# Where chunk 1's x projection takes its weights, one z tile for two chunks, casts in 4096-byte packets, and casts and turns at other slots

**Profile.** How to read it: one execution, slowest core, us unless ns; L and a number is a source line. 1 busy time by engine, 2 the same in 40 slices (tenths; PEclk the granted TensorE clock), 3 DMA queues, 4 the chain that set the end, 5 groups by cost and what they waited for, 6 DMA issues and landing times.

```text
span 2393.9 us, 34770 instructions; the slowest of 8 cores (2358.7 to 2393.9 us)
## 1 busy us (share of the span) xinstructions
PE 1887.7 (79%) x9115; PEld 905.7 (38%) x9270; DVE 1865.2 (78%) x2048; ACT 1551.0 (65%) x2553; POOL 1317.9 (55%) x1118
## 2 busy tenths in 40 slices
PE   6457766773477787778899888888886989887998
PEld 3223333331233343334344444444443444443444
DVE  1588777995787676989979989987889999885352
ACT  3488789993566887878446677885345767442650
POOL 1367666873565555456666666666665666672000
PEclk9778888885688998889999999999998999998999
DMA  8989998779888764886966545545564364655443
GB/s 146 237 229 224 263 226 255 201 200 159 259 265 247 235 203 156 224 249 184 232 208 189 171 118 153 157 121 153 188 215 136 118 167 133 159 191 177 150 140 124
DMA packets 298126, 452.56 MB, mean 189 GB/s; under 512 B 157552, under 2 KB 201968, under 8 KB 297456
## 3 DMA queue, kind: packets, MB, share of 16 engines
q1 hardware_dynamic: 294640, 429.22, 60.0%
q0 software_dynamic: 3296, 21.10, 6.8%
HBM read 386.81 MB, written 82.44 MB: 196 GB/s over the span
## 4 chain that ended last, share of the span: by engine, by line
PE 39%; DVE 19%; DMA 13%; ACT 12%; issue 10%; DVEq 4%; SPq 3%; POOL 1%; ACTq 0%; POOLq 0%
DVE H_t L1416 12%; PE ps L1572 9%; PE ps L1598 6%; PE u_ps L1624 5%; ACT a_t L1057 4%; PE y_ps L1609 4%; PE ps L1500 3%; DMA xt<-x 3%; PE ps L1516 3%; DMA pf<-w_u 3%; PE ps L1584 3%; PE u_ps L1572 2%; ACT L1192 2%; DMA wdt_s<-w_dt 1%; ACT pf L1153 1%
## 5 line engine op out<-in xcount | busy, mean ns | idle before, releaser
L1018 POOL TENSOR_TENSOR hc<-H_t,Cb 128x512 bf16<-128x512 f32 x1024 | 1231.3, 1208 | 802.7 <-DVE H_t L1416 768.4
L1416 DVE TENSOR_TENSOR_SCAN H_t<-a_t,h_state,u_ps 128x512 f32<-128x512 f32 x1024 | 1253.8, 1263 | 100.6 <-PE u_ps L1624 68.8
L1057 ACT ACTIVATE a_t<-dtb,A_all 128x512 f32<-128x512 bf16 x1024 | 680.4, 713 | 165.5 <-DVE H_t L1416 165.1
L1624 PE MATMUL u_ps<-diag,wT 128*128 128x256 bf16 x2048 | 339.8, 293 | 259.6 <-DVE H_t L1416 258.5
L1572 PE MATMUL ps<-wF,xqF 128*128 128x512 fp8e4 x1736 | 430.2, 396 | 65.0 <-ACT gu L1125 39.5
L1624 PEld LDWEIGHTS u_ps<-diag,wT 128*128 128x128 bf16 x2048 | 200.4, 103 | 457.3 <-issue 361.9
L1609 PE MATMUL y_ps<-hc,ident 128*128 128x512 bf16 x935 | 310.6, 409 | 73.6 <-POOL hc L1018 39.9
L1572 PEld LDWEIGHTS ps<-wF,xqF 128*128 128x128 bf16 x1736 | 172.1, 101 | 268.1 <-issue 101.7
L1051 ACT COPY h_state<-H_t 128x2 f32<-128x2 f32 x384 | 72.1, 188 | 295.8 <-DVE H_t L1416 294.6
L1500 PE MATMUL ps<-xs,wF 128*128 128x512 bf16 x997 | 245.7, 389 | 3.9 <-ACT szev L1119 1.1
L1516 PE MATMUL ps<-xnF,wI 128*128 128x512 bf16 x749 | 198.6, 412 | 22.7 <-DMA wI<-win_s 15.9
(11 more groups left out here) (143 smaller groups left out, 1645.1 us busy)
## 6 DMA issues: line engine op xcount, KB each, us to landing
wF<-wq_s SPq DMA_DIRECT2D x192, 512.0 KB, 3.9
pf<-w_g SPq DMA_DIRECT2D x64, 512.0 KB, 6.9
pf<-w_u SPq DMA_DIRECT2D x64, 512.0 KB, 7.5
wF<-wout_s SPq DMA_DIRECT2D x64, 512.0 KB, 4.6
wF<-wdt_s SPq DMA_DIRECT2D x62, 512.0 KB, 5.3
wI<-win_s SPq DMA_DIRECT2D x112, 256.0 KB, 5.2
pf<-w_d SPq DMA_DIRECT2D x32, 512.0 KB, 5.1
xt<-x SPq DMA_DIRECT2D x28, 512.0 KB, 6.4
```

Source lines behind the costliest of these rows:

```text
L1018: gp.tensor_tensor(blk(hc, t % RC), blk(H_t, t % RH), blk(Cb, t % N), ALU.mult).then_inc(s_hc, 1)
L1057: sc.activation(blk(a_t, tau % RA), blk(dtb, k % 3), ACTF.Exp, scale=A_all[:, tau % SL:tau % SL + 1]).then_inc(s_exp, 1)
L1416: ve.tensor_tensor_scan(blk(H_t, tau % RH), blk(a_t, tau % RA), u_tile(tau), h_state[:, at:at + 1], ALU.mult, ALU.add).then_inc(s_scan, 1)
L1624: m = te.matmul(u_ps[:, at:at + 256], blk(wT[k % 3], b, 128), diag[:, dg:dg + 256], start=True, stop=True)
```

**Timings so far.**

- profiled execution, its own time: 2395.77 us
- span of its slowest core (core 6): 2393.9 us
- span of the cores: 2358.7 to 2393.9 us
- busy share PE / VectorE / ScalarE / GpSimd: 79% / 78% / 65% / 55%
- one scan: median 1265 ns, first at 73.3 us, last at 2164.2 us
- 0 to 160 us: DMA share, GB/s, granted clock: 0.91, 202, 0.82
- 160 to 220 us: 0.92, 242, 0.85
- 400 to 460 us: VectorE and ScalarE busy, DMA share: 47.40 and 53.57 of 60 us, 0.74
- 460 to 520 us: the same: 53.95 and 58.63 of 60 us, 0.76
- 540 to 606 us: the same: 31.27 and 18.69 of 66 us, 0.95
- 1250 to 1700 us: 229 scans, DMA share 0.54

**Reference program.**

```python
# x: (8, 2048, 1024); D_INNER 2048, STATE_SIZE 16, INNER 4096
xz = einsum('bld,ed->ble', layernorm(x), W_in)
x_ssm, z = split(xz, 2, axis=-1)
A = -exp(A_log)
B_mat, C_mat = x_ssm @ W_B.T, x_ssm @ W_C.T
dt = softplus(x_ssm @ W_dt.T + b_dt)
# for each time step
h = exp(min(dt_t[..., None] * A, 20)) * h + dt_t[..., None] * B_t[:, None, :] * x_t[..., None]
y_t = einsum('bdn,bn->bd', h, C_t)
#
y = (y + x_ssm * D) * silu(z)
x = x + (y @ W_out.T) * sigmoid(output_gate)
# feed-forward: activations rounded to 8 bit, weights to -1, 0, 1 times mean(abs(w))
h = layernorm(x)
x = x + bitlinear(silu(bitlinear(h, w_gate)) * bitlinear(h, w_up), w_down)
```

**Patch.** Chunk 1's x projection (16 tiles) moves from slots 48 to about 192 to slots 17 to 47 and multiplies by the weights in `wx0`; so `pf` is loaded from slot 48 on, and the 96 reading steps of chunk 0 lie in slots 54 to 252 (before: 18 to 252). The token tiles 4 to 7, which chunk 1's projection needs, are loaded at slots -34, -32, -10 and -8 (before: 1, 7, 13, 19). z of chunk 0 and of chunk 1 for one channel tile are computed in neighbouring slots from one tile of `wI`, which is loaded once. The casts of z lie at slots 4, 14 and 24 (before: 14, 70, 126), those of `w_out` at 212 and 228 (before: 244 and 256), and all casts into DRAM are written as rows of 4096 bytes dealt over 16. The transpose of chunk 2's tokens (`xnturn`) goes from slot 232 to 246.

```diff
--- before.py
+++ after.py
@@ -65,7 +65,12 @@
     xz = xz_parts(ch + 1) if ch + 1 < NCH else []
     ffn, nf = [], [0] * 16
     if ch == 0:
-        nx = [0, 0, 0] + [3] * 9 + [2, 2, 1, 0]
+        nx = [0] * 16
+        streams[1].extend(spread(17, 31, xz[:EC]))
+        streams[1].append((52, (("z", 1, 0), 0)))
+        for c in range(1, EC):
+            at = c * N if c % 2 else (c - 1) * N + 8
+            streams[1].extend([(at, (("z", 0, c), 0)), (at + 1, (("z", 1, c), 0))])
     else:
 
         nx = [0, 0, 3, 9, 2, 2, 2, 0, 2, 0, 2, 0, 2, 8, 0, 0]
@@ -87,8 +92,6 @@
             streams[0].extend(spread(t0 + c * N + 2, 6, items))
         more = xz[:nx[c]]
         xz = xz[nx[c]:]
-        if ch == 0 and c % 2 == 1:
-            more = [(("z", 0, j), 0) for j in (c, c + 1) if j < EC] + more
         if c == 13 and ch + 1 < NCH:
             more = more + [(("bc", ch + 1), s) for s in range(2)]
         if c == 14 and ch + 1 < NCH:
@@ -114,7 +117,7 @@
     out += [(-16, (("bc", 0), 0)), (-15, (("bc", 0), 1)), (-13, (("bt", 0), 0))]
     out += [(-11 + s, q) for s, q in enumerate(dt_parts(0, 1))]
 
-    out += [(6 * (tg - 4) + 14 + h, (("tr", tg, h), 0)) for tg in range(4, 8)
+    out += [(at + h, (("tr", tg, h), 0)) for tg, at in ((4, 0), (5, 2), (6, 6), (7, 12))
             for h in range(2)]
     return out + [(8, (("z", 0, 0), 0))]
 
@@ -149,7 +152,7 @@
 
 
 STREAMS = [[], first_parts(), [], [(_t, (("ms", _m), 0)) for _m, _t in
-                                   ((0, 98), (1, 177), (2, SL + 149))]]
+                                   ((0, 123), (1, 191), (2, SL + 149))]]
 for _ch in range(NCH):
     for _all, _more in zip(STREAMS, stage_parts(_ch)):
         _all.extend(_more)
@@ -316,8 +319,7 @@
 XT = []
 for _tg in range(2):
     XT.append(("n", _tg, BEGIN, BEGIN + 2 + 2 * _tg))
-for _tg in range(4, 8):
-    XT.append(("n", _tg, 6 * (_tg - 4) + 1, 6 * (_tg - 4) + 9))
+XT += [("n", 4, -34, -20), ("n", 5, -32, -17), ("n", 6, -10, 0), ("n", 7, -8, 4)]
 for _tg in range(8, 16):
     XT.append(("n", _tg, (_tg - 6) * N + 2, (_tg - 6) * N + 10))
 for _p in range(NCH):
@@ -343,14 +345,14 @@
         put("dve", _t2 + (1 if _tg < 4 else 3), "ln1", _tg)
         if _tg >= 8:
             put("sp", _t2 + 5, "xnstore", _tg)
-put("sp", 14 * N + 8, "xnturn", 2)
+put("sp", 15 * N + 6, "xnturn", 2)
 put("sp", SL + 14 * N + 8, "xnturn", 3)
 
 
 PREP = []
 for _i, (_pass, _m, _j) in enumerate([(a, m, j) for a in ("abs", "tern") for m in range(2)
                                       for j in range(32)]):
-    PREP.append((_pass, _m, _j, _i * 79 // 32 + 18 if _i < 96 else SL + (_i - 96) * 9 // 4))
+    PREP.append((_pass, _m, _j, _i * 67 // 32 + 54 if _i < 96 else SL + (_i - 96) * 9 // 4))
 for _j in range(32):
     PREP.append(("abs", 2, _j, SL + 75 + _j * 9 // 4))
 for _j in range(32):
@@ -373,7 +375,7 @@
         _q = PREP[PBEFORE[_i]]
         _free = _q[3] + (0 if _q[0] == "abs" else 2 if PBEFORE[_i] < NP0 else 1)
     _t0 = max(_t - (11 if _i < NP1 else 4), _free + 1,
-              4 + 7 * min(_i // 2, 3))
+              48)
     assert _t0 < _t, (_i, _t0, _t)
     put("sp", _t0, "pload", _i)
     if _pass == "abs":
@@ -435,8 +437,8 @@
          + [(BEGIN + 8, "first", 0), (BEGIN + 9, "first", 1),
             (BEGIN + 10, "dt", 1), (BEGIN + 11, "z", 0)]
          + sorted([(32 * j - 62, "dt", j) for j in range(2, 8)]
-                  + [(56 * j - 42, "z", j) for j in range(1, 4)]
-                  + [(SL - 12 + 12 * j, "o", j) for j in range(2)]))
+                  + [(10 * j - 6, "z", j) for j in range(1, 4)]
+                  + [(SL - 44 + 16 * j, "o", j) for j in range(2)]))
 CAST = {c[1:]: i for i, c in enumerate(CASTS)}
 CAST_AT = {c[1:]: c[0] for c in CASTS}
 for _i, _c in enumerate(CASTS):
@@ -456,8 +458,8 @@
         return "F", ("w" + kind, key[1], key[3] // 2, key[2])
     if kind == "d":
         return "F", ("wd", key[1], key[2], key[3], s // 2)
-    if kind in "xz" and key[0:2] != ("x", 0):
-        return "I", ("w" + kind, key[1], key[2])
+    if kind in "xz" and key[0:2] not in (("x", 0), ("x", 1)):
+        return "I", ("w" + kind, key[1] if key[1] > 1 or key[2] == 0 else 0, key[2])
     return None, None
 
 
@@ -899,7 +901,7 @@
             m, j = PREP[i][1:3]
             if i < RP:
                 sp.wait_ge(s_wxst[i // 2], 16)
-                sp.wait_ge(s_part, part_value(("x", 0, EC - 1)))
+                sp.wait_ge(s_part, part_value(("x", 1, EC - 1)))
             elif i == NP1:
                 sp.wait_ge(s_ln2, 4)
                 for s in s_x1st:
@@ -1005,7 +1007,10 @@
                 r, dst, src = slice(j * 256, j * 256 + 256), wdt_s, w_dt
             else:
                 r, dst, src = slice(j * 512, j * 512 + 512), wout_s, w_out
-            gp.dma_start(out=dst[r, :], in_=src[r, :]).then_inc(s_cast[i], 16)
+            rows = 2 if kind == "z" else 1
+            gp.dma_start(out=dst[r, :].rearrange("(b a r) f -> a b (r f)", a=16, r=rows),
+                         in_=src[r, :].rearrange("(b a r) f -> a b (r f)", a=16, r=rows)
+                         ).then_inc(s_cast[i], 16)
 
         for t, work in slots("pool"):
             for w in work:
@@ -1501,8 +1506,9 @@
                                   start=(k == 0), stop=(k == EC - 1))
             elif kind in "xz":
                 _, ch, c = key
-                if kind == "x" and ch == 0:
-                    te.wait_ge(s_cast[CAST["x", c // 2]], 16)
+                if kind == "x" and ch < 2:
+                    if ch == 0:
+                        te.wait_ge(s_cast[CAST["x", c // 2]], 16)
                     wt = blk(wx0, c, 1024)
                 else:
                     wt = weights(key, s)
```

**Forecast.** The static order lets a late transfer stop every engine, at the scans' start and at the border of chunks 0 and 1. Gains of 20 + 50 - 8 = 62 us off 2394 gave 2332 us, range 2290 to 2378 us.

**After the run.** Run time went down by 0.6%.

Over 20 executions of each kernel the median went from 2394.78 to 2376.98 us. The ratio of after to before is 0.994, 95% interval 0.992 to 0.9959. At 2394 us that is a gain of 10 to 19 us, 14 us in the middle, where 62 us were forecast. Some executions are disturbed, with cores of one die at a lower granted clock; the ratios leave them out.

What follows compares the result with a forecast made beforehand.

Steps and rivals of the forecast that it cites:

- The border: Border of chunks 0 and 1: earlier w_out casts gain 43 us, plus about 7 us from the backlog; 8 us net charged.
- SyncE would find the casts finished: Border of chunks 0 and 1: with the casts 32 and 28 slots earlier SyncE finds them finished, gain 43 us.
- The DMA share of 0.75: Stretch the w_out casts move into: its DMA share was 0.75; the casts bring 33 us of all 16 engines.
- the load of 31.8 us at the border: Border of chunks 0 and 1: the chain holds 27.9 us for the w_out cast, then 31.8 us for this load queued behind.
- the 15 scans in 66 us: Border of chunks 0 and 1: at 1.56 us each these scans are worth 23 us, so 43 us are lost.
- the backlog behind the casts: Behind the border casts: about 7 us more gained, on top of 43 us.
- The start: Start of the scans: 35 us of waits removed, 4 us lost in the prologue, 12 us to TensorE; gain near 20 us.
- the 47 us of waits for token tiles: Start of the scans: VectorE waits 26.0 and 21.0 us for chunk 1's token tiles; 35 us taken as removed.
- 4 us in the prologue: Ahead of the first scan: the prologue carries 1 MB more, taken as 4 us lost.
- 12 us of TensorE's: Slots 17 to 47: 16 projections enter at a low clock, taken as 12 us lost to TensorE.
- the 8 MB saved: 31 tiles of 256 KB no longer loaded pay back about the casts' 33 us at 240 GB/s; 8 us net charged.
- The route to no gain: Slots 54 to 255: denser reading, casts and ScalarE stretch each by 0.25 us, 50 us, ending at 2385 us; no separate chance.

**Why the prediction was wrong.**

**The main cause.** The kernel became 0.6% faster (ratio 0.994, 0.992 to 0.9959), not 2.6%, because the stall of the two w_out casts moved with them and kept its length. Before the change slots 224 to 272 took 126.5 us, mean over the cores, and after it 127.8 us. With the two casts left out altogether they took 108.4 us. So the casts cost about 18 us at the border of chunks 0 and 1 and 19 us some 30 slots ahead of it.

**The border (forecast a gain of 50 us, less 8 us for both the casts' new place and the denser reading; measured none).** Three steps failed. The first is that SyncE would find the casts finished, and that this frees the scans. It does find them finished, but while a cast runs the other transfers land late wherever the cast lies. In the new place ScalarE waited 18.1 us at a time for a 128 KB store of ternary weights that took 33.87 us to land on core 6. With the casts left out the slowest such store took 6.2 to 8.6 us on the eight cores, and with them 27.0 to 33.9 us. The DMA share of 0.75, which I read as room, did not help a transfer that is in flight beside a cast.

The second is a reading of the chain: I took the load of 31.8 us at the border as queued behind the cast. It was issued at 572.8 us, after the first cast had landed (568.4) and 4.4 us before the second was issued (577.2). The store of 33.87 us was likewise issued 7.9 us ahead of the second cast, and it landed 3.2 us before it. So a cast also slows what is already under way. The Trainium skill, DMA: Bandwidth & Descriptors, section Queues, rings and completion order, says that each DMA engine takes turns between its queues, a whole packet at a time. By that, smaller rows in the casts could let a store through sooner; no run here shows it: with the casts written as whole blocks again the same slots took 128.7 us instead of 127.8.

The third is the size. I priced the 15 scans in 66 us at 1.56 us a slot, the pace of another stretch, and called the other 43 us lost. Without any w_out cast the 48 slots around the border still took 108.4 us, 2.26 us a slot, so what the casts cost there was 18 us. Even a perfect removal could not have given 43. Nor did the 7 us come that I added for the backlog behind the casts: slots 260 to 320 took 130.9 us before and 130.6 after.

**The start (forecast a gain of 20 us by slot 48; measured a loss of 8).** The forecast was 35 us of the 47 us of waits for token tiles removed, less 4 us in the prologue (the work ahead of the first scan) and 12 us of TensorE's. The first term was mis-sized most. Slots 0 to 32 took 80.2 us before and 67.3 after, a gain of 13 us. Two new waits stood there, 19.2 us for a cast of w_dt and 22.6 us for a store of silu(z) in flight beside a z cast. The z casts, which the change packs into slots 4 to 24, I had not priced at all. With them back at slots 14, 70 and 126 slots 0 to 32 took 56.8 us, so they cost about 10 us there. Even then the gain is 23 us and not 35. In the kernel before the long token loads were themselves in flight while a cast ran (on core 6 the load of 26.0 us from 78.4 us on, a w_dt cast from 81.5 to 96.9 us), but no run took that cast away.

The prologue took 12 us and not 4. The layer norm of a token tile stands in VectorE's list ahead of scan 0, and its load stands on the chain from 72.9 to 75.6 us on, by core, just where the first scan used to start (73.4 us). Begun four slots later, with the load left alone, the first scan started at 73.7 us instead of 85.3. Most of this was lost again in the next slots: at slot 48 that kernel was ahead of the changed one by 1.6 us only. Slots 32 to 48 took 31.9 us instead of 23.2, and 23.4 us with chunk 1's x projections elsewhere, so these cost 8 us of the 12 allowed for TensorE.

**Slots 48 to 224 (taken as no gain; measured a gain of 19 us, 302.9 against 322.1).** I set the 8 MB saved against the casts. The saved bytes were worth nothing: loading every z tile twice again, 4 MB, left the stretch at 303.2 us. What counted was the work that left it. With chunk 1's x projections back in it, the stretch took 319.1 us, and with the z casts back in it 310.7 us. These 19 us paid for the loss at the start and gave the 10 us by which the changed kernel leads at slot 272.

**The route to no gain.** I had named one: that the denser reading, the casts and ScalarE stretch slots 54 to 255 by 50 us. (62 us less 50 us gives 2382 us, not the 2385 I wrote.) It did not happen as told: without the w_out casts slots 224 to 240 took 28.4 us, where the kernel before took 26.7, and slots 48 to 224 became faster. Only the casts made slots 224 to 240 slow, 50.2 us. That the time came out near this route's is luck.

**What stays open.** The prices of the x projections and the z casts, 16 and 8 us, add up to 24 us and not 19, and whether the rest is the price of the denser reading was not tried. Nor was it tried whether the casts of w_out would be free in a place with no reading steps. The turn of chunk 2's tokens at slot 246 was not moved alone. With the w_out casts at their old slots, and the turn at 246 behind one of them, the kernel took as long as the one before (ratio 1.0004, 0.9967 to 1.0041); whether the early casts need the late turn was not tried.

**What to carry to other kernels.**

A transfer that stalls others is not cured by moving it to where the DMA share leaves room: find first what will be in flight beside it in the new place, here a store whose buffer ScalarE needed. The price of a stall is the stretch with the cause against the same slots without it, never against the pace of another stretch. In a static order, an instruction put ahead of the first step on the limiting engine must have its data by then, so look at the slot of its load and at its landing time. What an earlier start is worth is read some slots later: of the 12 us here, 1.6 were left at slot 48.

**What the runs showed of the hardware.**

- A cast of w_out (2048 KB written as bf16 from f32) took 29.1 us to land on core 6. A 128 KB store issued 7.9 us ahead of it took 33.87 us. Without the two casts such stores had a median of 4.8 us on this core from 470 to 540 us, and with them 17.4 us.
- The issue of the DMA transpose occupied SyncE for 25.42 us when the cast had been issued 1.3 us before it (25.1 to 30.0 us on the eight cores), and for 7.73 us with no cast about; in the kernel before it took 5.69 us on the same core. All that SyncE issues after it waits as well.
- Rows of 4096 bytes or whole blocks made no difference that could be seen: ratios 0.994 (0.992 to 0.9959) and 0.9911 (0.988 to 0.9941), slots 224 to 272 at 127.8 and 128.7 us, though the packets went from 3296 to 6656.
- TensorE was granted full clock, 1.00, from 110 to 153 us with one z cast in flight there and 205 matmuls that kept it busy for 39.28 of the 43 us, and 0.84 with three z casts and 149 matmuls in 31.65 us, with waits between them; 1.00 is the level of 2.4 GHz, and 0.84 a mean of both levels. The Trainium skill, TensorE: Matmul & The Clock Gate, section Part 1: The HAM clock gate, says that the gate goes by how busy TensorE has been of late; these two rows agree.
